# Spectral layer: Toeplitz triangles in five 128-wide blocks, and the next unit's second products issued ahead of the third mixing

**Trace summary.** The page is one execution under the profiler, slowest core; times in us unless marked ns, Lnnn a source line. Parts: engine busy times, 40 slices in busy tenths (PEclk is TensorE's granted clock), DMA queues, the critical chain, the costliest instruction groups (busy, mean ns, idle before and its releaser), DMA issues. The chain is left out here.

```text
span 7910.3 us, 162162 instructions
## 1 busy us (share of the span) xinstructions
PE 7273.5 (92%) x59438; PEld 6109.5 (77%) x59442; DVE 5923.5 (75%) x9534; ACT 4062.3 (51%) x8513; POOL 3698.6 (47%) x2460
## 2 busy tenths in 40 slices
PE   7999989999799997999957999789879999999999
PEld 6888758887588885888836888546659989899898
DVE  7999979999799996999945777455555555555555
ACT  5887658876488774888711333225442222222222
POOL 4888738887388882888827766120000000000000
PEclk9999989999899998999979999889989999999999
DMA  2333213332133321333337766100013333343332
GB/s 61 91 91 89 75 56 91 91 89 83 47 92 91 89 85 45 91 91 90 88 121 233 231 200 190 55 2 1 0 39 101 112 97 104 91 122 105 99 112 86
DMA packets 557442, 736.79 MB, mean 93 GB/s; under 512 B 51687, under 2 KB 495112, under 8 KB 554801
## 3 DMA queue, kind: packets, MB, share of 16 engines
q1 hardware_dynamic: 505009, 559.24, 24.1%
q0 software_dynamic: 51840, 169.91, 7.3%
HBM read 695.36 MB, written 33.60 MB: 92 GB/s over the span
## 5 line engine op out<-in xcount | busy, mean ns | idle before, releaser
L591 POOL TENSOR_TENSOR l_arena<-l_arena 128x768 f32<-128x768 f32 x1536 | 2778.7, 1824 | 470.5 <-DVE l_arena L541 409.0
L541 DVE TENSOR_TENSOR_SCAN l_arena<-l_arena,psum 128x384 f32<-128x384 f32 x3072 | 2869.7, 986 | 76.9 <-PE psum L382 41.6
L475 ACT ACTIVATE l_arena<-l_arena,l_A 128x384 f32<-128x384 f32 x3072 | 1665.4, 604 | 81.6 <-DVE l_arena L541 81.5
L384 PE MATMUL psum<-l_arena 128*128 128x128 f32 x11520 | 1579.8, 284 | 28.8 <-DVE l_arena L541 26.9
L384 PEld LDWEIGHTS psum<-l_arena 128*128 128x128 f32 x11520 | 1406.0, 192 | 185.3 <-issue 114.6
L395 PE MATMUL psum<-l_ident,l_arena 128*128 128x128 f32 x9216 | 1260.6, 273 | 53.0 <-ACT l_yT L481 45.4
L395 PEld LDWEIGHTS psum<-l_ident,l_arena 128*128 128x128 f32 x9216 | 1054.1, 141 | 64.2 <-POOL l_arena L591 41.4
L2210 POOL TENSOR_TENSOR st_xd<-st_xr 128x384 f32<-128x384 f32 x8 | 7.8, 998 | 2108.2 <-DVE st_xr L2200 2108.2
L1148 POOL DMA_INDIRECT l_G<-neighbours,l_idx x648 | 621.2, 959 | 392.2 <-issue 188.6
L465 ACT ACTIVATE l_arena<-l_arena,l_BT 128x256 f32<-128x256 f32 x1728 | 746.6, 496 | 7.5
L2428 DVE TENSOR_TENSOR st_Uc<-psum,st_pair 128x384 f32<-128x384 f32 x256 | 142.8, 558 | 767.4 <-ACT st_pair L2472 767.4
(11 more groups left out here) (424 smaller groups left out, 9873.2 us busy)
## 6 DMA issues: line engine op xcount, KB each, us to landing
l_arena<-c_rows SPq DMA_DIRECT2D x1536, 192.0 KB, 3.0
st_FS<-filter_sums SPq DMA_DIRECT2D x128, 962.5 KB, 8.8
st_F<-filter_parts SPq DMA_DIRECT2D x128, 320.5 KB, 6.7
neighbours<-l_xt SPq DMA_DIRECT2D x256, 72.0 KB
st_mab<-in_st_mp SPq DMA_DIRECT2D x68, 256.0 KB, 9.0
st_mab<-in_st_mm SPq DMA_DIRECT2D x68, 256.0 KB, 6.7
l_G<-neighbours,l_idx POOLq DMA_INDIRECT x648, 3.7
l_gnx<-in_x SPq DMA_DIRECT2D x4, 1152.0 KB, 5.9
```

What stands on the lines that cost most here:

```text
L384: mm = pe.matmul(ps[:, o:o + P], dtuT[:, g % 2, t, h * P:(h + 1) * P], diagB[:, rank[s] % 3, t, :], start=True, stop=True)
L475: act.activation(decay[:, s % NDC, h, :], dtv[:, g % 2, h, :], ACT.Exp, scale=A[:, g // NRC, h, n:n + 1]).then_inc(s_exp, 1)
L541: dve.tensor_tensor_scan(hbuf[:, n, h, flip], decay[:, s % NDC, h, flip], ps[:, BANK * (2 * (s % 2) + h):BANK * (2 * (s % 2) + h) + RC][:, ...
L591: pool.tensor_tensor(hC[:, s % NHC], hbuf[:, s % NS], Cs[:, s % NCS, :].unsqueeze(1).broadcast_to([P, 2, RC]), ALU.mult).then_inc(s_hc, 1)
```

**Old kernel.**

| what | value |
|---|---|
| time, median of 3 runs | 7904.39 us (7902.78 to 7906.53) |
| the profiled execution: its time, its span | 7912.14 us, 7910.3 us |
| TensorE busy, share of the span | 7273.5 us, 92% |
| VectorE busy | 5923.5 us, 75% |
| ScalarE busy | 4062.3 us, 51% |
| triangles (L2306), busy TensorE | 589.6 us, 4608 matmuls |
| mixing (L2334), busy TensorE | 679.8 us, 4096 matmul records |

**Task.**

```python
U_plus = jnp.fft.irfft(Vf[None, :, :, None] * Uf_p[:, :, None, :], n=n, axis=1)[:, :sl]
U_minus = jnp.fft.irfft(Vf[None, :, :, None] * Uf_m[:, :, None, :], n=n, axis=1)[:, :sl]
U_minus = U_minus * sgn[None, :, None, None]
...
out = jnp.einsum('btkd,k,kde->bte', U_plus, s, Mpp)
out = out + jnp.einsum('btkd,k,kde->bte', U_minus, s, Mpm)
...
for i, frac in enumerate((1, 2, 4, 8)):
    xi = x[:, :T // frac]
    si = _stu(xi, sigma, phi, M_u[i], M_phi_plus[i], M_phi_minus[i])
```

**Change tried.** A triangle of three 128-blocks was three products over 384, 256 and 128 columns (times three float16 parts). It becomes five block products of 128 columns: the two corner blocks of the diagonal and a shared one, with a difference of neighbouring blocks of the sequence (`edge`) as a fifth stationary operand and a sixth set of summed filter taps (`FS[..., 5]`). The fifth product lands in the last 128 columns of the LOW bank and is added to the middle block and subtracted from the last one, on VectorE: two operations for the first part (on ScalarE's copy `low_s`, now 512 columns wide) and two for the third part (from PSUM). The second products of the next unit (`second`) are issued before the third part of this unit is mixed, and the first part is mixed after the third part's triangle and own products. Per sequence one more group of transposes makes the two difference blocks; they and `xd` lie in buffers of the mixing matrices.

```diff
-SETS, SETW = 5, RC + P
+SETS, SETW = 6, RC + P
...
-        xd = sb("xd", [P, 2, RC])
-        NX = 2 * (HB + LB) + 2 * 3 * LB
+        NX = 2 * (HB + LB) + 2 * 3 * LB + 2
...
-        Uc = sb("Uc", [P, 3, RC])
+        Uc, low_s = sb("Uc", [P, 2, RC]), sb("low_s", [P, BANK])
...
+        xe_at = (mab[:].rearrange("p r a m c -> p (r a m c)"), Wm[:].rearrange("p r z m c -> p (r z m c)"))
+        xe = [flat[:, 0:9 * C].rearrange("p (g e c) -> p g e c", g=3, e=3) for flat in xe_at]
+        xf = [flat[:, 9 * C:10 * C] for flat in xe_at]
+        xd = xe_at[0][:, 10 * C:10 * C + 2 * RC].rearrange("p (q x) -> p q x", q=2)
...
+                st.link(dve.tensor_tensor(threes[:, 3], taps[:, 0:SETW], taps[:, P:P + SETW], ALU.add))
...
+                        pool.tensor_tensor(xf[q], xr[:, q, 2 * RC:2 * RC + P], xr[:, q, 2 * RC + P:2 * RC + 2 * P], ALU.subtract).then_inc(s_xd, 1)
...
-                    def triangle(u, x0):
+                    def triangle(u, x0, edge):
 
                         r, z, q, shift = shape(u)
-                        for j in range(LB):
+                        two = FS[:, :, :, :, 5]
+                        terms = [(0, x0, F, 0), (1, x0 + 1, two, 0), (2, x0, two, P), (2, x0 + 2, F, 0), (3, edge, F, P)]
+                        for n, (i, blk, tap, at) in enumerate(terms):
                             for m, (xpart, fpart) in enumerate(PARTS):
-                                mm = pe.matmul(ps[:, LOW + j * P:LOW + RC], xt[:, xpart, x0 + j, :], F[:, r, fpart, z, shift:shift + RC - j * P],
-                                               start=(j + m == 0), stop=(j == LB - 1 and m == 2), skip_group_check=True)
+                                mm = pe.matmul(ps[:, LOW + i * P:LOW + (i + 1) * P], xt[:, xpart, blk, :],
+                                               tap[:, r, fpart, z, shift + at:shift + at + P],
+                                               start=(n + m == 0), stop=(n == 4 and m == 2), skip_group_check=True)
...
-                            mm = pe.matmul(ps[:, o:o + hi - lo], Wm[:, r, z, m, :], Uc[:, c, lo - c * RC:hi - c * RC],
+                            src = low_s if c == 0 else Uc[:, c - 1]
+                            mm = pe.matmul(ps[:, o:o + hi - lo], Wm[:, r, z, m, :], src[:, lo - c * RC:hi - c * RC],
...
-                        triangle(u, u % 2 * HB).then_inc(s_cv, 1)
+                        triangle(u, u % 2 * HB, PAIR0 + 9 * (u % 2) + 1).then_inc(s_cv, 1)
+
+                    def second(u, copied):
+                        pe.wait_ge(s_ea, copied + 2)
+                        own(u, OWN, 3, u % 2 * HB + LB, False)
+                        pairs(u, FS[:, :, :, :, 0], 1, False).then_inc(s_cv, 1)
 
                     pe.wait_ge(s_fl[0], (b * (KF // 2) + 1) * 64)
                     shared(0)
                     shared_pairs(0)
                     first(0)
+                    second(0, b * KF * NU * 4)
 
                     def filters_pair(i, last):
                         unit = (b * KF + i * 2) * NU
                         for u in range(2 * NU):
                             r, q = u // NU, u % 2
-                            done = (unit + u) * 8 + 16
+                            done = (unit + u) * 12 + 24
                             copied = (unit + u) * 4
-                            pe.wait_ge(s_ea, copied + 2)
-                            own(u, OWN, 3, q * HB + LB, False)
-                            pairs(u, FS[:, :, :, :, 0], 1, False).then_inc(s_cv, 1)
+                            pe.wait_ge(s_ea, copied + 3)
+                            triangle(u, q * HB + 2 * LB, EDGE0 + q)
+                            own(u, LOW, 4, q * HB, False).then_inc(s_cv, 1)
                             if u % NU == 0:
                                 pe.wait_ge(s_wm[r], use(i, r) + 1)
-                            pe.wait_ge(s_ea, copied + 3)
+                            pe.wait_ge(s_ed, done + 2)
                             mix(u, 0)
-                            triangle(u, q * HB + 2 * LB)
-                            own(u, LOW, 4, q * HB, False).then_inc(s_cv, 1)
                             pe.wait_ge(s_ea, copied + 4)
                             pairs(u, FS[:, :, :, :, 1], 0, True).then_inc(s_cv, 1)
-                            pe.wait_ge(s_ed, done + 3)
+                            pe.wait_ge(s_ed, done + 5)
                             mix(u, 1)
                             v = (u + 1) % (2 * NU)
                             if not (last and v == 0):
                                 if v % NU == 0:
                                     pe.wait_ge(s_fl[v // NU], (b * (KF // 2) + i + (1 if v else 2)) * 64)
                                 shared(v)
-                                pe.wait_ge(s_ed, done + 5)
+                                pe.wait_ge(s_ed, done + 9)
                                 shared_pairs(v)
                                 first(v)
-                            pe.wait_ge(s_ed, done + 8)
+                                second(v, copied + 4)
+                            pe.wait_ge(s_ed, done + 12)
                             mm = mix(u, 2)
...
-                            second, third = Uc[:, 1, :], Uc[:, 2, :]
+                            at = (unit + u) * 12 + 24
+                            second, third = Uc[:, 0, :], Uc[:, 1, :]
+                            low_ps, edge_s = ps[:, LOW:LOW + BANK], low_s[:, RC:]
+                            dve.wait_ge(s_ea, (unit + u) * 4 + 3)
+                            dve.tensor_tensor(low_s[:, P:2 * P], low_s[:, P:2 * P], edge_s, ALU.add).then_inc(s_ed, 1)
+                            dve.tensor_tensor(low_s[:, 2 * P:RC], low_s[:, 2 * P:RC], edge_s, ALU.subtract).then_inc(s_ed, 1)
...
-                            dve.tensor_tensor(third, ps[:, LOW:LOW + RC], own_s[:, u % 2, :], ALU.subtract).then_inc(s_ed, 1)
+                            dve.tensor_tensor(third, low_ps[:, 0:RC], own_s[:, u % 2, :], ALU.subtract).then_inc(s_ed, 1)
+                            dve.wait_ge(s_ed, at + 6)
+                            dve.tensor_tensor(third[:, P:2 * P], third[:, P:2 * P], low_ps[:, RC:], ALU.add).then_inc(s_ed, 1)
+                            dve.tensor_tensor(third[:, 2 * P:], third[:, 2 * P:], low_ps[:, RC:], ALU.subtract).then_inc(s_ed, 1)
                             dve.wait_ge(s_cv, (unit + u) * 5 + 5)
                             dve.tensor_tensor(pair_2[:], ps[:, PAIR:PAIR + RC], pair_s[:, u % 2, :], ALU.subtract).then_inc(s_ed, 1)
-                            dve.wait_ge(s_ed, at + 5)
+                            dve.wait_ge(s_ed, at + 9)
...
-                            act.activation(Uc[:, 0, :], ps[:, LOW:LOW + RC], ACT.Copy).then_inc(s_ea, 1)
+                            act.activation(low_s[:], ps[:, LOW:LOW + BANK], ACT.Copy).then_inc(s_ea, 1)
```

More of the change, by code:

```diff
@@ L2044, in layer3_spectral @@
         sums = mab[0:NF].rearrange("p r a m c -> p (r a m c)")[:, 0:2 * SR].rearrange("p (g x) -> p g x", g=2)
-        threes = xr[0:NF].rearrange("p q x -> p (q x)")[:, 0:3 * SETW].rearrange("p (g x) -> p g x", g=3)
+        threes = xr[0:NF].rearrange("p q x -> p (q x)")[:, 0:4 * SETW].rearrange("p (g x) -> p g x", g=4)
         sets_h, sets_l = (parts_at[:, 2 * (P + HL) + i * SETS * SETW:2 * (P + HL) + (i + 1) * SETS * SETW]
                           .rearrange("p (g x) -> p g x", g=SETS) for i in range(2))
-        xe = [flat[:, 0:9 * C].rearrange("p (g e c) -> p g e c", g=3, e=3) for flat in (
-            mab[:].rearrange("p r a m c -> p (r a m c)"), Wm[:].rearrange("p r z m c -> p (r z m c)"))]
+        xe_at = (mab[:].rearrange("p r a m c -> p (r a m c)"), Wm[:].rearrange("p r z m c -> p (r z m c)"))
+        xe = [flat[:, 0:9 * C].rearrange("p (g e c) -> p g e c", g=3, e=3) for flat in xe_at]
+        xf = [flat[:, 9 * C:10 * C] for flat in xe_at]
+        xd = xe_at[0][:, 10 * C:10 * C + 2 * RC].rearrange("p (q x) -> p q x", q=2)
         top, top_inv, top_rep = sb("top", [NF, 1]), sb("top_inv", [NF, 1]), sb("top_rep", [NF, P])
@@ L2084, in _ @@
                 st = Steps(dve, s_v)
-                dve.sem_inc(s_ed, 16)
+                dve.sem_inc(s_ed, 24)
                 dve.memset(xp[:, 0:KU - 1], 0.0)
@@ L2124, in _ @@
                 st.mark(dve.tensor_tensor(threes[:, 0], threes[:, 0], tap[:, 2 * P:2 * P + SETW], ALU.add))
-                st.link(dve.tensor_tensor(threes[:, 1:3], threes[:, 1:3], sums[:, :, 2 * P:2 * P + SETW], ALU.add))
-                for at, n, of in ((0, 2, sums[:, :, P:P + SETW]), (2, 3, threes)):
+                st.mark(dve.tensor_tensor(threes[:, 1:3], threes[:, 1:3], sums[:, :, 2 * P:2 * P + SETW], ALU.add))
+                st.link(dve.tensor_tensor(threes[:, 3], taps[:, 0:SETW], taps[:, P:P + SETW], ALU.add))
+                for at, n, of in ((0, 2, sums[:, :, P:P + SETW]), (2, 4, threes)):
                     dve.tensor_copy(sets_h[:, at:at + n], of).then_inc(s_th, 1)
                 dve.wait_ge(s_th, 4)
```

(45 more changed lines are left out.)

**Forecast.** The prediction took TensorE, the matrix engine, to bound the spectral loop. From 7904 us it took 72 for shorter triangles, added 95 for waits on copies and 11 for VectorE and transposes: 7938 us, range 7885 to 7985.

**After the run.** The edit hardly moved the run time (+0.49%).

The kernel takes 7945.18 us (median of 8 runs, 7939.65 to 7947.01) against 7905.29 us before (median of 8 runs): the ratio is 1.0049, with a 95% interval of 1.0038 to 1.0060, so it is slower by 40 us, and by 30 to 47 us with that interval. The profiled execution took 7936.44 us.

What follows compares the result with a forecast made beforehand.

Steps and rivals of the forecast that it cites:

- TensorE sets the time here: Spectral loop: the matrix engine is the limit, busy 99.76 of 100 us, so work saved and waits made count in full.
- The triangles save 0.28 us a unit, 72 us: Two triangles a unit, 256 units: fifteen 128-column products take 0.85 us instead of 0.99, saving 72 us in all.
- The copies are exposed, 0.35 to 0.40 us a unit: Next unit's second products, directly after the triangle: TensorE waits for ScalarE's second copy in every unit, adding about 95 us.
- VectorE's four operations cost 5 us: Four more 128-column operations a unit, partly offset by 0.53 us more time before TensorE's wait on VectorE: 5 us more.
- The added transposes cost 6 us: The transposes added by the change: estimated to add 6 us to the kernel.
- The sum: Whole kernel: 7904 - 72 + 95 + 11 = 7938 us, with a chance of 0.62 for slower.

**Why the prediction was right.**

It forecast 7938 us and slower; 7945 us was measured, against 7905 before. The main cause: TensorE, which is the limit in the spectral loop, waits 0.37 us in each of the 256 units for ScalarE's second copy (93.9 us in the whole trace), because the second products of the next unit, moved to right behind the first triangle, wait for both copies of the shared products before either bank is written. That eats the 71 us that the shorter triangles save. With the own products made to wait for the first copy alone, and nothing else altered, the kernel took 7850.67 us, 0.993 of before, and a unit 6.98 us instead of 7.35.

- **TensorE sets the time here.** Said from a window in which it was busy for 99.76 us of 100. Right: taking 0.37 us of idle out of 256 units made the kernel about 94 us faster than the change as it was made.
- **The triangles save 0.28 us a unit, 72 us.** Fifteen products of 128 columns were priced at fifteen ninths of the time of nine, 15 x 0.057 = 0.85 us against 0.99. Right: where nothing is waited for, the time from the first product of a triangle to the first of the next group is 0.85 us after the change (median) and was 0.99. With the wait removed a unit is 7.26 - 6.98 = 0.28 us shorter than before, all but 0.01 us of it the triangles': about 71 us. The Trainium skill, page "TensorE: Matmul & The Clock Gate", section "Back-to-back issue gap", gives about 81 ns as the sustained spacing of 128-column matmuls that each load weights; by it fifteen would take an estimated 1.2 us and the triangle would be dearer than the old one. The trace disagrees: 0.51 us for nine such pairs, 57 ns each, before and after, and the measurement decides.
- **The copies are exposed, 0.35 to 0.40 us a unit.** This was taken from where the second copy ended in the trace before, 1.20 us after the triangle began to load, less the 0.85 us of the new triangle. Measured: 0.37 us, 94 us in all, beside a forecast of 95. The move by itself, with the old triangles, gave a wait of 0.23 us in each unit and 7936.48 us, 1.0039 of before: the longer triangle hides 0.14 us more of the same copies. "Consistent bubbles" is what the Trainium skill calls the same gap that repeats ("Perfetto Trace Analysis", section "Optimization Strategy"), and it names missing buffers as what they can mean. Here the gap repeats 256 times, but it was removed without any buffer being added: one wait covered two banks, and the copy of the bank needed first had ended 0.38 us before the other's.
- **VectorE's four operations cost 5 us.** Mis-sized, with the sign wrong: TensorE's wait for VectorE, in one unit of four, fell from 0.26 to 0.19 us, but the first such wait of each of the four sequences grew to 0.92 us. In all it was 16.4 us before and 15.0 after: 1 us given back. The mixing that moved out of the way gave VectorE's chain a little more time than its operations took: with the move alone 1.0 us of this wait was left, and the blocks bring 14 us of it back. What the move is worth to that chain shows where it is undone: with the five blocks alone in the old order, TensorE waited for VectorE for about 0.9, 0.2, 0.6 and 0 us in the four units of a filter, 109.9 us in all, and the kernel took 7948.06 us, 1.0052 of before. So neither order gives the saving as it stands: the old one makes TensorE wait for VectorE, the new one for ScalarE.
- **The added transposes cost 6 us.** Too little, and not the transposes alone (the last section has what else waits there). The stretch between the last first-copy of a sequence and the first one of the next grew from 44.69, 44.23 and 44.07 us to 46.90, 47.96 and 46.95: 2.9 us on average, about 12 us for four sequences if the first, whose start can't be read in this way, is like the others.
- **The sum.** -71 + 94 - 1 + 12 = 34 us by these terms, which is also what was forecast (-72 + 95 + 5 + 6). The two large terms were right for their reasons; that the sum fits so well is in part luck, for the two small ones missed by 6 us each, one up and one down. The trace itself has 1993.1 us from the first to the last of ScalarE's first copies, and had 1962.2: 31 us more, without the preparation of the first sequence. The measured 40 us has an interval from 30 to 47. What of the last few microseconds lies outside the loop is open: in the traces the start of the spectral loop alone differs by 10 us between kernels (5921 to 5931 us), and not by what was changed.

**What to carry to other kernels.**

Before work is moved ahead, read what used to run between a copy's start and the first instruction that waits for it: as far as the work that is left there no longer covers the copy, what was moved away or made shorter turns into a wait on the engine that sets the time (0.23 us here with the old triangles, 0.37 us with the shorter ones). When a wait appears in every pass, look whether it covers more than its first user needs; a wait for one copy ahead of each group, instead of for both ahead of the first, was worth 94 us here. And price a shorter operation together with the chain that feeds on it: the five blocks paid nothing in either order as long as TensorE had to wait for VectorE (old order) or for ScalarE (new order); with the move and the split wait together the kernel took 7850.67 us.

**What the runs showed that was not expected.**

Between two sequences the next one is reordered on VectorE, its differences are made on GpSimd, and TensorE transposes both. This preparation grew by 2.9 us on average for one added group of two transposes, and by 3.7 us in the case read here, the second of three. In the trace before, TensorE's first transpose there came 4.8 us after VectorE's first reordering copy (6901.93 and 6906.77 us), with "issue" given as what it waited for; after the change it was VectorE that waited for "issue", for 6.16 us. The waits of TensorE's loads there, after:

```profile
PEld psum L2245 <- DVE st_xr L2205: 10.5, 1, 10.5
PEld psum L2245 <- DVE st_xt L2208: 3.0, 3, 1.7
PEld psum L2294 <- issue: 2.6, 4, 1.8
PEld psum L2245 <- issue: 0.7, 1, 0.7
PEld psum L2300 <- issue: 0.3, 1, 0.3
```

Before, only the first transpose (10.6 us, "issue") and the first matmul behind the transposes (2.8 us) waited. The transposes themselves start equally late in both, 11.3 us behind the start of the last mixing; but GpSimd's differences, which wait for VectorE's copies, began 3.3 us ahead of the first transpose before, and 0.6 us behind it after (6903.48 against 6906.77, 6913.35 against 6912.73), and the transposes of the differences now wait: 3.0 + 0.7 us by these lines. The loads give VectorE's evictions as what ended most of it, the matmuls of the same transposes GpSimd's differences (lines 2219 and 2223). The times speak for GpSimd: the first of these transposes needed an eviction that began at 6914.57 us and took about 0.5, and differences that ended at 6917.37 (6915.27 + 2.10); it began at 6917.49. Why VectorE started late was not tried, so the cause of the late differences stays open.
